# A decoder kernel on one core: where the last normalisation is done, and how products are stored and loaded at a stage boundary

## The chip, the cores and the metric

The kernel runs on one core of one Trainium2 chip. A core has five engines that each follow their own list of instructions: TensorE (PE; its weight loads are shown apart as PEld), VectorE (DVE), ScalarE (ACT), GpSimd (POOL) and SyncE (SP), which here only issues DMAs. They meet through semaphores. The metric is device time in microseconds; lower is better.

## The reference, cut to what matters

Two decoder layers on `x` (4 batches of 1024 rows by 256), each of attention, cross attention and a feed-forward part, with a layer norm after each:

```python
x = _layernorm(x + _L0_attn_ref(x, ...))                # self-attention, 16 heads of 16
x = _layernorm(x + _L0_xattn_ref(x, ctx_1024, ...))     # cross attention, 16 heads of 64 on 77 context rows
x = _layernorm(x + _L0_ffn_ref(x, ...))                 # quantised weights and activations
x = _layernorm(x + _L1_attn_ref(x, ...)) ...            # retention, warping, second feed-forward part

def _layernorm(x, axis=-1, eps=1e-05):
    m = jnp.mean(x, axis=axis, keepdims=True)
    v = jnp.var(x, axis=axis, keepdims=True)
    return (x - m) / jnp.sqrt(v + eps)
```

In cross attention the keys and values come from the 77 context rows of a batch (`w_kv`), the output is projected by `w_out`, a bias is added, and the result is scaled by `tanh(gate)`. Since the context is short, the kernel multiplies weights together first: for each batch and head it forms `G` = query weights times keys, and `VW` = values times output weights times tanh(gate), 77 rows of 256 for each of 16 heads, and one more row for the bias: 1233 rows per batch.

## The kernel before

The program is a sequence of stages, each a block of five instruction lists with a barrier at its end: no engine begins the next stage before every engine has ended this one. A DMA that has been issued does not hold the barrier; an instruction that waits does. All of `x` stays in SBUF as `env.X`, 32 tiles of 128 rows, 8 tiles per batch (`TB`). Three stages matter here.

**`stage_self_attention`.** A batch's end is: DVE adds the projection to `X` and makes the statistics (`output_stats`, two tiles at a time, into `mv`), GpSimd makes the factors from them (`roots`, four small instructions, lines 403 to 406), and ACT scales the 8 tiles in place (`normal`, line 500). For batches 0 to 2 this lies beside the next batch. For the last batch (B - 1 = 3) it stands at the end of the stage.

**`stage_cross_weights`.** A list of 86 jobs; job n is done by PE into PSUM bank n % 4, and copied out by DVE (n even, line 946) or ACT (n odd, line 942). First 2 jobs turn the context, 4 turn the query weights, 16 make keys and values (`kv`), 32 make `G`, and 32 make the products `VW` (`vw`). A `vw` job k is one head and two batches: jobs 0 to 15 are batches 0 and 1, jobs 16 to 31 batches 2 and 3. The products come out head by head with 77 rows, but cross attention wants them in chunks of 128 rows, so they go through DRAM: the copy writes slot k % 4 of `vws` (in `env.room`), SP stores it to `vw_d` (line 905), and the copy of job k + 4 waits until that store has landed. The products are read back into `env.VW` in two lots, by `load_vw` (lines 890 and 891; per batch one DMA of 9 chunks of 128 rows and one of the last 81): for batches 0 and 1 by ACT, right after its copy of job 21, and for batches 2 and 3 by SP at the end of the stage, once all stores have landed.

**`stage_cross_attention`.** 32 tiles n, one after the other. SP first issues the loads of the feed-forward weights (`f0_weights.load`, lines 1478 to 1480) into the same `env.room`. DVE begins with statistics of tiles 0 to 2 (line 1062); PE uses `VW` of batch n // 8 in `weigh` (line 1291) and waits there for its loads to have landed (`vw_in`).

Of the kernel before, what the change touches and what calls it, by code (L numbers as in the profile page):

```python
# [15 lines left out]
P = 128  # L16
# [4 lines left out]
TB = S // P  # L21
# [230 lines left out]
def stage_self_attention(nc, env, A):  # L252

    with ExitStack() as ctx:
# [17 lines left out]
        mv = sb("mv", [P, TB, 2])  # L272
# [48 lines left out]
        with nc.Block() as block:  # L321
# [57 lines left out]
            def _(pool):  # L379
# [61 lines left out]
                roots(B - 1)  # L441

            @block.scalar
            def _(act):
# [80 lines left out]
                for t in range(TB):  # L525
                    normal(B - 1, t)
# [313 lines left out]

class CrossRaw:
# [3 lines left out]
    def __init__(self, nc, ctx, env):  # L845
# [11 lines left out]
        self.vw_in = [sem(f"vw_in{b}") for b in range(B)]  # L857


def stage_cross_weights(nc, env, A):  # L860

    with ExitStack() as ctx:
# [10 lines left out]
        vws = env.room[0:KV, 0:8 * D].rearrange("p (k b c) -> p k b c", k=4, b=2)  # L873
        done, tanhed, bo_done, bo_out = (sem(n) for n in ("w_done", "w_tanhed", "w_bo_done", "w_bo_out"))
        vw_out = [sem(f"w_vw_out{k}") for k in range(4)]
        kept = [sem("w_kept_dve"), sem("w_kept_act")]
        ps = env.banks
        vw_d = nc.dram_tensor("vw_d", [B, HK + 1, D], F32, kind="Internal").ap()
# [4 lines left out]

        def load_vw(queue, b0, stored):

            for slot in vw_out:
                queue.wait_ge(slot, 16 * stored // 4)
            queue.wait_ge(bo_out, 16 * B)
            for b in range(b0, b0 + 2):
                queue.dma_start(env.VW[:, b, 0:KC - 1, :], vw_d[b, 0:(KC - 1) * P, :].rearrange("(k p) n -> p k n", p=P)).then_inc(raw.vw_in[b], 16)  # L890
                queue.dma_start(env.VW[0:HK + 1 - (KC - 1) * P, b, KC - 1, :], vw_d[b, (KC - 1) * P:, :]).then_inc(raw.vw_in[b], 16)

        with nc.Block() as block:
            @block.sync
            def _(sp):
# [4 lines left out]
                for n, (kind, at) in enumerate(JOBS):  # L900
                    if kind == "vw":
                        h, b = at
                        k = n - first["vw"]
                        sp.wait_ge(kept[n % 2], n // 2 + 1)
                        sp.dma_start(vw_d[b:b + 2, h * KV:(h + 1) * KV, :].rearrange("b k n -> k b n"), vws[:, k % 4, :, :]).then_inc(vw_out[k % 4], 16)
                load_vw(sp, 2, 2 * HX)

            def keep(engine, copy, parity):

                for n, (kind, at) in enumerate(JOBS):  # L910
# [13 lines left out]
                    else:  # L924
# [3 lines left out]
                        if k >= 4:  # L928

                            engine.wait_ge(vw_out[k % 4], 16 * (k // 4))  # L930
                        ins = copy(vws[:, k % 4, :, :], o[0:KV, :].rearrange("p (b n) -> p b n", b=2), tanh_gate[0:KV, :])
                    ins.then_inc(kept[parity], 1)
                    if n == first["vw"] + HX + 5:
                        load_vw(engine, 0, HX)
# [2025 lines left out]
```

## Time and profile before

| | us |
|---|---|
| median of 3 runs (2193.33 to 2197.42) | 2194.39 |
| the profiled execution | 2189.65 |
| its span, first to last instruction | 2187.9 |
| self-attention, to the first instruction behind its barrier | 0 to 677.24 |
| cross weights | 677.24 to 754.39 |
| cross attention begins with its tiles | 754.39 |
| PE busy | 1853.9 (85%) |
| DVE busy | 1604.1 (73%) |
| ACT busy | 1071.5 (49%) |
| POOL busy | 625.0 (29%) |

The busy shares are averages over stages with different limits. What the change is worth is read at the two barriers and in the jobs between them: which instruction ends last before a barrier, and what it waited for. The stretch from 655 to 775 us is therefore looked at row by row.

### The profile page before, as it was taken

The numbers are of one execution on the slowest core, as the hardware profiler recorded it, in microseconds if no ns is written. First come the engines' busy times: TensorE is split into PE (matmuls) and PEld (weight loads), VectorE is DVE, ScalarE is ACT, GpSimd is POOL, SyncE is SP. The second block draws the span as 40 slices with busy tenths as digits, with TensorE's granted clock in tenths as the row PEclk, the third lists the DMA queues.
The fourth block names the chain that finished last, engine by engine and source line by source line (L and its number), as shares of the span: only waits on it lengthen the run. The fifth ranks groups of instructions, "written<-read, shape, count | busy, mean of one in ns | idle before, by whom it ended". The sixth has DMA issues, their size and how long they took to land. (4 is left out here: it accounts for less than half of the span.)

```text
span 2187.9 us, 28819 instructions
## 1 busy us (share of the span) xinstructions
PE 1853.9 (85%) x8960; PEld 1074.6 (49%) x8960; DVE 1604.1 (73%) x4000; ACT 1071.5 (49%) x2744; POOL 625.0 (29%) x952
## 2 busy tenths in 40 slices
PE   6999999999997699999989989798897300699997
PEld 3354444544435366666744434575444100376675
DVE  3877868768743378888754888665888699699995
ACT  2466666667673265556623877342333300245443
POOL 5123232132110012112100450142323003367775
PEclk8899999999999799999989999899999555799999
DMA  8435154055010700000000000003001100000000
GB/s 187 86 58 89 30 85 84 9 98 85 2 59 20 228 2 1 1 1 1 1 1 0 0 0 0 20 0 94 1 18 30 25 0 21 16 15 15 15 16 20
DMA packets 57054, 78.53 MB, mean 36 GB/s; under 512 B 21332, under 2 KB 46283, under 8 KB 53195
## 3 DMA queue, kind: packets, MB, share of 16 engines
q1 hardware_dynamic: 52075, 73.83, 16.1%
q10 hardware_dynamic: 4832, 2.92, 0.5%
q8 instruction: 70, 1.15, 0.2%
q14 instruction: 77, 0.63, 0.1%
HBM read 49.28 MB, written 27.06 MB: 35 GB/s over the span
## 5 line engine op out<-in xcount | busy, mean ns | idle before, releaser
L554 DVE TENSOR_REDUCE nm<-banks 128x1 f32<-128x512 f32 (+3 forms) x608 | 368.8, 656 | 128.4 <-PE banks L750 103.3
L494 ACT ACTIVATE PT<-banks 128x512 f32<-128x512 f32 (+3 forms) x768 | 345.2, 493 | 189.6 <-PE banks L763 176.1
L1757 PE MATMUL banks<-XT,wguT 128*128 128x512 f32 x576 | 253.6, 603 | 8.5 <-ACT room L1749 5.0
L763 PE MATMUL banks<-Qs,XT 99*128 99x512 bf16 (+3 forms) x768 | 249.0, 331 | 10.4 <-ACT PT L494 10.1
L746 PE MATMUL banks<-XT,Qs 96*128 96x512 bf16 (+3 forms) x768 | 235.6, 338 | 20.3 <-DVE nm L554 11.0
L1208 ACT ACTIVATE Pr<-banks,nmx 128x77 f32<-128x77 f32 x512 | 159.0, 329 | 86.4 <-DVE nmx L1080 86.3
L426 POOL TENSOR_SCALAR_AFFINE_SELECT PT<-PT 128x512 f32<-128x512 f32 x128 | 81.3, 635 | 375.3 <-ACT PT L494 375.3
L1757 PEld LDWEIGHTS banks<-XT,wguT 128*128 128x128 f32 x576 | 111.3, 194 | 148.6 <-issue 133.3
L778 PE MATMUL banks<-PT,V 128*32 128x512 f32 (+3 forms) x1536 | 163.7, 498 | 0.0
L2609 PE MATMUL banks<-wguT,h_xqT 128*128 128x352 f32 x512 | 159.7, 465 | 0.1
L763 PEld LDWEIGHTS banks<-Qs,XT 99*128 99x128 bf16 x768 | 73.5, 98 | 172.9 <-ACT PT L494 121.8
L1257 PE MATMUL banks<-G,xnT 128*128 128x462 f32 (+1 forms) x384 | 150.8, 517 | 0.9 <-ACT xnT L1217 0.9
L1291 PE MATMUL banks<-VW,PrT 128*128 128x256 f32 (+1 forms) x640 | 143.6, 379 | 0.0
L2651 PE MATMUL banks<-ctx,path 77*128 77x256 bf16 x96 | 17.4, 294 | 146.2 <-PEq L54 142.5
L1291 PEld LDWEIGHTS banks<-VW,PrT 128*128 128x128 f32 (+1 forms) x640 | 119.2, 190 | 15.1
L2609 PEld LDWEIGHTS banks<-wguT,h_xqT 128*128 128x128 f32 x512 | 96.3, 193 | 49.8 <-issue 2.3
L1171 POOL TENSOR_TENSOR xvar<-xmv,eps 128x1 f32<-128x1 f32 x64 | 12.2, 190 | 342.4 <-DVE xmv L1065 177.0
L746 PEld LDWEIGHTS banks<-XT,Qs 96*128 96x128 bf16 x768 | 76.4, 100 | 65.4 <-DVE nm L554 32.7
L1208 ACT ACTIVATION_READ_ACCUMULATOR Pr<-banks,nmx 128x1 f32 x512 | 106.8, 209 | 0.0
L750 PE MATMUL banks<-mask_qk,identb 128*128 128x128 bf16 x512 | 102.5, 225 | 0.0
L2661 PE MATMUL banks<-wdT,h_hqT 128*128 128x256 f32 (+1 forms) x384 | 96.3, 393 | 2.4 <-ACT h_hqT L2703 2.4
L1859 PE MATMUL banks<-wdT,room 128*128 128x256 f32 x384 | 90.8, 388 | 4.0 <-DVE room L1809 3.4
(348 smaller groups left out, 3738.0 us busy)
## 6 DMA issues: line engine op xcount, KB each, us to landing
parts_d<-part SPq DMA_DIRECT2D x96, 128.0 KB, 2.4
Qs<-parts_d SPq DMA_DIRECT2D x96, 128.0 KB, 5.1
XT<-parts_d SPq DMA_DIRECT2D x16, 384.0 KB, 9.5
vw_d<-room SPq DMA_DIRECT2D x32, 154.0 KB
X<-in_x_dram SPq DMA_DIRECT2D x4, 1024.0 KB, 10.9
XT<-parts_d SPq DMA_DIRECT2D x16, 256.0 KB, 6.3
out_dram<-vt_xo SPq DMA_DIRECT2D x32, 128.0 KB, 1.7
D_d<-costs SPq DMA_DIRECT2D x4, 648.0 KB, 8.9
```

Source lines behind the costliest of these rows:

```text
L494: act.activation(PT[:, K % 3, h, 0:n], scores_at(G, k, h)[:, 0:n], ACT.Exp, scale=HD0 ** -0.5).then_inc(exp_done, 1)
L554: dve.tensor_reduce(out, a, AX.X, ALU.max, negate=True).then_inc(s_maxed, 1)
L746: mm = pe.matmul(o[:, a * stride:a * stride + k1 - k0], Qs[0:ROWS, G % NG, h, t * P:(t + 1) * P], Ks[0:ROWS, G % NG, h, k0:k1], start=True ...
L750: mm = pe.matmul(o[:, e - P:e], env.identb[:], env.mask_qk[:], start=False, stop=True, skip_group_check=True)
L763: mm = pe.matmul(o[:, 0:q1 - q0], Ks[0:ROWSM, G % NG, h, j * P:(j + 1) * P], Qs[0:ROWSM, G % NG, h, q0:q1], start=True, stop=True)
L778: mm = pe.matmul(psO[32 * h:32 * h + 32, q0 - 512 * c:512], V[:, (G // NG) % 2, j, GH * (G % NG) + h, :], PT[:, K % 3, h, 0:q1 - q0], star ...
L1208: ins = act.activation(Pr[:, u, h * KV:(h + 1) * KV], psS[:, u, k, (h - h0) * KV:(h - h0 + 1) * KV], ACT.Exp, bias=nmx[:, u, h:h + 1], acc ...
L1257: mm = pe.matmul(psS[:, u, k, 0:(h1 - h0) * KV], xnT[:, u, c, :], g, start=c == 0, stop=c == CH - 1)
L1291: mm = pe.matmul(psY[:, 0:D], PrT[0:w, u, c, :], v, start=c == 0, stop=c == KC - 1)
L1757: mm = pe.matmul(ps[:, m, :], env.wguT[:, c, k, m * P:(m + 1) * P], env.XT[:, c, BLK * b:BLK * b + BLK], start=c == 0, stop=c == CH - 1)
L2609: mm = pe.matmul(ps[:, 2 * k + half, 0:HALF], xqT[:, u, c, :], env.wguT[:, c, k, half * HALF:(half + 1) * HALF], start=c == 0, stop=c == C ...
L2661: mm = pe.matmul(ps[:, Y, 0:D], hqT[0:w, u, c, :], env.wdT[0:w, c, :], start=c == 0, stop=c == M1 - 1)
```

## The change

1. The last batch's normalisation leaves self-attention. `roots(B - 1)` and the 8 ACT instructions are taken out; `mv` becomes a buffer that outlives the stage (`env.cross_raw.mv`). In cross weights, where GpSimd had nothing, it makes the factors (4 instructions) and scales the 8 tiles itself (8 `tensor_scalar` of 128x256).
2. `vws` has 8 slots (`SLOTS_VW`) and not 4: the copy of job k waits for the store of job k - 8.
3. The products are loaded in pieces, 4 per batch (3 of 3 chunks, and the last 81 rows), all by SP. For batches 0 and 1 a piece is issued ahead of each store of jobs 20 to 27, and ahead of the first one SP waits for the stores of jobs 0 to 15.
4. The loads of batches 2 and 3 go to the start of cross attention, ahead of the feed-forward weights; SP waits there for all stores.

```diff
@@ stage_self_attention
-        mv = sb("mv", [P, TB, 2])
+        mv = env.cross_raw.mv
...
-                roots(B - 1)
...
-                for t in range(TB):
-                    normal(B - 1, t)
@@ CrossRaw
+SLOTS_VW, VW_PARTS, LOADS_FROM = 8, 4, 20
+    def load_vw(self, env, queue, b, part):
+        if part < 3:
+            chunks = slice(3 * part, 3 * part + 3)
+            queue.dma_start(env.VW[:, b, chunks, :], self.vw_d[b, 3 * part * P:(3 * part + 3) * P, :].rearrange("(k p) n -> p k n", p=P)).then_inc(self.vw_in[b], 16)
+        else:
+            queue.dma_start(env.VW[0:HK + 1 - (KC - 1) * P, b, KC - 1, :], self.vw_d[b, (KC - 1) * P:, :]).then_inc(self.vw_in[b], 16)
@@ stage_cross_weights, sync
+                        if k == LOADS_FROM:
+                            for slot in vw_out:
+                                sp.wait_ge(slot, 16 * HX // SLOTS_VW)
+                            sp.wait_ge(bo_out, 16 * B)
+                        if LOADS_FROM <= k < LOADS_FROM + 2 * VW_PARTS:
+                            raw.load_vw(env, sp, (k - LOADS_FROM) // VW_PARTS, (k - LOADS_FROM) % VW_PARTS)
                         sp.wait_ge(kept[n % 2], n // 2 + 1)
-                        sp.dma_start(vw_d[...], vws[:, k % 4, :, :]).then_inc(vw_out[k % 4], 16)
-                load_vw(sp, 2, 2 * HX)
+                        sp.dma_start(vw_d[...], vws[:, k % SLOTS_VW, :, :]).then_inc(vw_out[k % SLOTS_VW], 16)
@@ stage_cross_weights, gpsimd (new)
+                step.then(pool.tensor_tensor(var[:], raw.mv[:, :, 1], env.eps[:, 0:TB], ALU.add))
+                step.then(pool.tensor_tensor(rstd[:], var[:], env.mhalf[:, 0:TB], ALU.pow))
+                step.then(pool.tensor_tensor(shift[:], raw.mv[:, :, 0], rstd[:], ALU.mult))
+                step.then(pool.tensor_scalar(shift[:], shift[:], -1.0, None, ALU.mult))
+                for k in range(TB):
+                    x = env.X[:, TB * (B - 1) + k, :]
+                    pool.tensor_scalar(x, x, rstd[:, k:k + 1], shift[:, k:k + 1], ALU.mult, ALU.add).then_inc(normal, 1)
+                pool.wait_ge(normal, TB)
@@ stage_cross_weights, copies of DVE and ACT
-                        if k >= 4:
-                            engine.wait_ge(vw_out[k % 4], 16 * (k // 4))
+                        if k >= SLOTS_VW:
+                            engine.wait_ge(vw_out[k % SLOTS_VW], 16 * (k // SLOTS_VW))
...
-                    if n == first["vw"] + HX + 5:
-                        load_vw(engine, 0, HX)
@@ stage_cross_attention, sync
+                for slot in env.cross_raw.vw_out:
+                    sp.wait_ge(slot, 16 * 2 * HX // SLOTS_VW)
+                for b in (2, 3):
+                    for part in range(VW_PARTS):
+                        env.cross_raw.load_vw(env, sp, b, part)
                 env.f0_weights.load(sp, A)
...
-                            pe.wait_ge(env.cross_raw.vw_in[n // TB], 32)
+                            pe.wait_ge(env.cross_raw.vw_in[n // TB], 16 * VW_PARTS)
```

On ACT, from the end of self-attention to the end of cross weights, before (`PT` and `xT` are attention's own, `room` is the slots, `VW<-vw_d` the loads of products):

```order
L472 ACTIVATE xT<-banks,b_in 128x512 x4
L500 ACTIVATE X<-X,shift,rstd 128x256 x8
L321 UNCONDITIONAL_BRANCH
L936 UNCONDITIONAL_BRANCH
L939 ACTIVATE tanh_gate<-gate 128x1
L941 ACTIVATE ctx<-ctx,tanh_gate 1x256
L942 ACTIVATE cT<-banks 128x308
L942 ACTIVATE wqT<-banks 128x512 x2
L942 ACTIVATE kvT<-banks 128x308 x8
L942 ACTIVATE G<-banks 128x4x77 x16
L942 ACTIVATE room<-banks,tanh_gate 77x512 x11
L890 DMA VW<-vw_d 128x9x256
```

and now:

```order
L471 ACTIVATE xT<-banks,b_in 128x512 x4
L321 UNCONDITIONAL_BRANCH
L954 UNCONDITIONAL_BRANCH
L957 ACTIVATE tanh_gate<-gate 128x1
L959 ACTIVATE ctx<-ctx,tanh_gate 1x256
L960 ACTIVATE cT<-banks 128x308
L960 ACTIVATE wqT<-banks 128x512 x2
L960 ACTIVATE kvT<-banks 128x308 x8
L960 ACTIVATE G<-banks 128x4x77 x16
L960 ACTIVATE room<-banks,tanh_gate 77x512 x16
```

The 8 scalings ahead of the barrier are gone from ACT, and its 16 product copies stand in one row, with no load between them.

On SP, cross weights and the start of cross attention, before:

```order
L905 DMA vw_d<-room 77x2x256 x32
L890 DMA VW<-vw_d 128x9x256
L891 DMA VW<-vw_d 81x256
L890 DMA VW<-vw_d 128x9x256
L891 DMA VW<-vw_d 81x256
L893 UNCONDITIONAL_BRANCH
L1051 UNCONDITIONAL_BRANCH
L1478 DMA room<-in_L_ffn_w_gate_dram 128x6x256
```

and now, the first half of the pieces (four more like it follow up to the store of job 27):

```order
L913 DMA vw_d<-room 77x2x256 x20
L866 DMA VW<-vw_d 128x3x256
L913 DMA vw_d<-room 77x2x256
L866 DMA VW<-vw_d 128x3x256
L913 DMA vw_d<-room 77x2x256
L866 DMA VW<-vw_d 128x3x256
L913 DMA vw_d<-room 77x2x256
L868 DMA VW<-vw_d 81x256
L913 DMA vw_d<-room 77x2x256
L866 DMA VW<-vw_d 128x3x256
```

The four loads that stood between the last store and the barrier are behind it, and eight smaller ones, which were ACT's, stand between the stores of jobs 19 and 27.

On GpSimd, from the end of self-attention to the start of cross attention, now (before, the four instructions on `var`, `rstd` and `shift` stood ahead of the branch of line 321, and nothing stood between the two barriers):

```order
L426 AFFINE_SELECT PT<-PT 128x4x128 x21
L321 UNCONDITIONAL_BRANCH
L53 ISA x2
L916 UNCONDITIONAL_BRANCH
L919 TENSOR_TENSOR w_var<-x_mv,eps 128x8
L920 TENSOR_TENSOR w_rstd<-w_var,mhalf 128x8
L921 TENSOR_TENSOR w_shift<-x_mv,w_rstd 128x8
L922 TENSOR_SCALAR w_shift<-w_shift 128x8
L925 TENSOR_SCALAR X<-X,w_rstd,w_shift 128x256 x8
L895 UNCONDITIONAL_BRANCH
```

Twelve instructions have come to lie between the barriers on an engine that had none there.

## Rows read from the trace of the kernel before

**Rows 1.** Timeline about the first barrier: start, us, engine, work [idle before it <-releaser].

```profile
659.87 7.07 PE L711 MATMUL banks<-w_outT,xT 128*128 128x256 f32 x32
...
669.06 0.15 DVE L606 BATCH_NORM_AGGREGATE mv<-st 128x2 f32<-128x6 f32 x1
669.30 0.20 POOL L403 TENSOR_TENSOR var<-mv,eps 128x8 f32<-128x8 f32 x1 [13.57 <-DVE mv L606]
669.58 1.67 POOL L404 TENSOR_TENSOR rstd<-var,mhalf 128x8 f32<-128x8 f32 x1
...
671.61 0.24 POOL L406 TENSOR_SCALAR shift<-shift 128x8 f32<-128x8 f32 x1
671.89 4.04 ACT L500 ACTIVATE X<-X,shift,rstd 128x256 f32<-128x256 f32 x8 [10.99 <-POOL shift L406]
677.24 0.37 SPq L896 DMA_DIRECT2D XT<-in_L_xattn_w_out_dram  x1
...
677.28 1.26 PE L963 MATMUL banks<-ident,ctx 77*128 77x77 f32 x8 [10.35 <-PEq L54]
...
682.73 16.82 PE L970 MATMUL banks<-cT,XT 128*128 128x308 f32 x64 [0.78 <-ACT wqT L942]
```

**Rows 2.** Timeline of the product jobs.

```profile
712.09 3.91 PE L979 MATMUL banks<-XT,kvT 64*77 64x256 f32 x32 [0.61 <-ACT G L942]
...
713.96 33.34 SPq L905 DMA_DIRECT2D vw_d<-room  x32
...
716.34 0.75 DVE L946 TENSOR_SCALAR room<-banks,tanh_gate 77x512 f32<-77x512 f32 x1 [1.54 <-DMA vw_d<-room]
...
732.18 3.74 ACTq L891 DMA_DIRECT2D VW<-vw_d  x1
...
736.03 0.68 ACT L942 ACTIVATE room<-banks,tanh_gate 77x512 f32<-77x512 f32 x1 [4.87 <-issue]
...
743.25 0.68 ACT L942 ACTIVATE room<-banks,tanh_gate 77x512 f32<-77x512 f32 x1 [5.13 <-DMA vw_d<-room]
```

**Rows 3.** Groups of instructions by line in the stretch 712 to 747.5 us.

```profile
L946 DVE TENSOR_SCALAR room<-banks,tanh_gate 77x512 f32<-77x512 f32 x16 | 11.9, 747 | 22.8 <-DMA vw_d<-room 16.6 <-PE banks L979 6.1
L942 ACT ACTIVATE room<-banks,tanh_gate 77x512 f32<-77x512 f32 x16 | 10.9, 683 | 24.1 <-DMA vw_d<-room 17.8 <-issue 4.9 <-PE banks L979 1.5
```

**Rows 4.** Timeline about the second barrier, and PE's first use of the products.

```profile
749.92 0.39 SPq L890 DMA_DIRECT2D VW<-vw_d  x1
750.34 0.53 SPq L891 DMA_DIRECT2D VW<-vw_d  x1
750.92 0.38 SPq L890 DMA_DIRECT2D VW<-vw_d  x1
751.34 2.08 SPq L891 DMA_DIRECT2D VW<-vw_d  x1
754.39 0.40 SPq L1478 DMA_DIRECT2D room<-in_L_ffn_w_gate_dram  x1
...
774.93 3.40 PE L1291 MATMUL banks<-VW,PrT 128*128 128x256 f32 x15
```

**Rows 5.** Groups of GpSimd by line over the whole span, nearest to the new scaling.

```profile
L388 POOL TENSOR_TENSOR X<-X,b_out 128x2048 f32<-128x2048 f32 x4 | 18.1, 4527 | 0.0
L1400 POOL COPY X<-rt_xo 128x256 f32<-128x256 f32 x32 | 23.1, 761 | 0.0
L1400 POOL COPY X<-room 128x256 f32 x24 | 9.5, 396 | 16.5 <-DVE room L1383 16.5
L2445 POOL TENSOR_SCALAR room<-d_rows 128x270 bf16<-128x270 f32 x1 | 1.1, 1137 | 2.0 <-DVE d_rows L2510 2.0
```

**Rows 6.** Windows: us, PE, PEld, DVE, ACT, POOL busy (x), PEclk, DMA share, GB/s.

```profile
666.90:671.80 4.90, 0.04 (x1) 0.00 (x0) 2.04 (x8) 0.00 (x0) 2.26 (x4) 0.98 0.00 0
671.80:677.20 5.40, 0.00 (x0) 0.00 (x0) 0.00 (x0) 4.04 (x8) 0.05 (x1) 0.50 0.00 0
677.30:681.80 4.50, 4.50 (x24) 4.25 (x24) 1.83 (x3) 1.70 (x4) 0.00 (x0) 0.50 0.75 226
```

**Rows 7.** The page's DMA issues: the size of a store.

```profile
vw_d<-room SPq DMA_DIRECT2D x32, 154.0 KB
```

**Rows 8.** Windows with only stores (the first two), with stores and loads, with only loads.

```profile
715.00:717.00 2.00, 1.01 (x10) 0.55 (x7) 0.66 (x1) 0.00 (x0) 0.00 (x0) 1.00 0.69 212
718.00:730.00 12.00, 11.94 (x61) 7.27 (x60) 5.22 (x8) 4.78 (x7) 0.00 (x0) 0.86 0.61 186
734.00:740.00 6.00, 3.24 (x13) 2.05 (x14) 1.49 (x2) 1.37 (x2) 0.00 (x0) 0.70 1.04 355
760.00:764.00 4.00, 4.00 (x7) 1.79 (x6) 0.64 (x1) 1.63 (x11) 0.00 (x0) 0.53 1.10 352
```

**Rows 9.** PE's instructions with `VW`: min/median/max ns, first and last start in us.

```profile
L1291 PEld LDWEIGHTS banks<-VW,PrT x640: 186/190/193, 774.8 to 1104.1; 128*128 128x128 f32 x160
```

More of the change, by code:

```diff
@@ L857, in __init__ @@
         self.vw_in = [sem(f"vw_in{b}") for b in range(B)]
+        self.vw_out, self.bo_out = [sem(f"vw_out{k}") for k in range(SLOTS_VW)], sem("bo_out")
+        self.vw_d = nc.dram_tensor("vw_d", [B, HK + 1, D], F32, kind="Internal").ap()
+        self.mv = ctx.enter_context(nc.sbuf_tensor("x3_mv", [P, TB, 2], F32))
+    def load_vw(self, env, queue, b, part):
[4 more added lines that the diff above has]
+            queue.dma_start(env.VW[0:HK + 1 - (KC - 1) * P, b, KC - 1, :], self.vw_d[b, (KC - 1) * P:, :]).then_inc(self.vw_in[b], 16)
 def stage_cross_weights(nc, env, A):
@@ L872, in stage_cross_weights @@
         kvT = sb("kvT", [P, 2 * INNER // P, CK])
-        vws = env.room[0:KV, 0:8 * D].rearrange("p (k b c) -> p k b c", k=4, b=2)
-        done, tanhed, bo_done, bo_out = (sem(n) for n in ("w_done", "w_tanhed", "w_bo_done", "w_bo_out"))
-        vw_out = [sem(f"w_vw_out{k}") for k in range(4)]
+        vws = env.room[0:KV, 0:2 * SLOTS_VW * D].rearrange("p (k b c) -> p k b c", k=SLOTS_VW, b=2)
+        var, rstd, shift = (sb("w_" + n, [P, TB]) for n in ("var", "rstd", "shift"))
+        done, tanhed, bo_done, norm_step, normal = (sem(n) for n in ("w_done", "w_tanhed", "w_bo_done", "w_norm_step", "w_normal"))
+        vw_out, bo_out, vw_d = raw.vw_out, raw.bo_out, raw.vw_d
         kept = [sem("w_kept_dve"), sem("w_kept_act")]
         ps = env.banks
-        vw_d = nc.dram_tensor("vw_d", [B, HK + 1, D], F32, kind="Internal").ap()
         JOBS = ([("ctx", c) for c in range(CH)] + [("wq", m) for m in range(0, 8, 2)] + [("kv", m) for m in range(16)]
@@ L882, in stage_cross_weights @@
         first = {kind: min(n for n, j in enumerate(JOBS) if j[0] == kind) for kind in ("kv", "g", "vw")}
[L884 to L891, printed above, removed]
         with nc.Block() as block:
@@ L903, in _ @@
                         k = n - first["vw"]
-                        sp.wait_ge(kept[n % 2], n // 2 + 1)
-                        sp.dma_start(vw_d[b:b + 2, h * KV:(h + 1) * KV, :].rearrange("b k n -> k b n"), vws[:, k % 4, :, :]).then_inc(vw_out[k % 4], 16)
-                load_vw(sp, 2, 2 * HX)
+                        if k == LOADS_FROM:
[4 more added lines that the diff above has]
+                            raw.load_vw(env, sp, (k - LOADS_FROM) // VW_PARTS, (k - LOADS_FROM) % VW_PARTS)
+                        sp.wait_ge(kept[n % 2], n // 2 + 1)
+                        sp.dma_start(vw_d[b:b + 2, h * KV:(h + 1) * KV, :].rearrange("b k n -> k b n"),
+                                     vws[:, k % SLOTS_VW, :, :]).then_inc(vw_out[k % SLOTS_VW], 16)
+            @block.gpsimd
+            def _(pool):
+                step = Steps(pool, norm_step)
+                step.then(pool.tensor_tensor(var[:], raw.mv[:, :, 1], env.eps[:, 0:TB], ALU.add))
[6 more added lines that the diff above has]
+                pool.wait_ge(normal, TB)
             def keep(engine, copy, parity):
@@ L927, in keep @@
                             engine.wait_ge(tanhed, 1)
-                        if k >= 4:
-                            engine.wait_ge(vw_out[k % 4], 16 * (k // 4))
-                        ins = copy(vws[:, k % 4, :, :], o[0:KV, :].rearrange("p (b n) -> p b n", b=2), tanh_gate[0:KV, :])
+                        if k >= SLOTS_VW:
+                            engine.wait_ge(vw_out[k % SLOTS_VW], 16 * (k // SLOTS_VW))
+                        ins = copy(vws[:, k % SLOTS_VW, :, :], o[0:KV, :].rearrange("p (b n) -> p b n", b=2), tanh_gate[0:KV, :])
                     ins.then_inc(kept[parity], 1)
-                    if n == first["vw"] + HX + 5:
-                        load_vw(engine, 0, HX)
             @block.scalar
```

## The prediction

> **What bounds the kernel now.** Three views, in this order. First the timeline about the barrier that ends self-attention [rows 1]: the reader sees PE stop at 659.87 + 7.07 = 666.94, DVE end its last statistics at 669.06 + 0.15 = 669.21, and then only a chain: GpSimd's four small instructions (669.30 to 671.85) and eight scalings on ACT (671.89 to 675.93). The next stage begins at 677.24, 1.31 us after the last of them. Nothing else works in those 6.7 us, so they are on the path. Second the product jobs [rows 2] and their groups [rows 3]: in 35 us DVE works 11.9 us and ACT 10.9; they idle 16.6 and 17.8 us behind stores that have not landed, and ACT 4.9 us more in its own DMA issues (the last one took 3.74 us). The path is: copy, store, landing, copy of four jobs later. Third the second barrier [rows 4]: the last store has been issued by 713.96 + 33.34 = 747.30, SP then waits for it to land, issues four loads (749.92 to 751.34 + 2.08 = 753.42), and the next stage begins at 754.39, 0.97 us later. Every other engine is done by then. Behind this barrier the work is the same as before, so what is gained at it stays, unless a load arrives late.
>
> **Part 1, the normalisation.** Removed from the path: from DVE's end 669.21 to ACT's end 675.93 = 6.72 us, the barrier costing the same 1.3. PE, ACT and SP are done earlier than DVE, so DVE is the next to be waited for: -6.7 us, firm to 0.3. The work comes back on GpSimd between barriers: the four small ones 2.6 us [rows 1], and eight of 128x256, for which no row stands. From below 0.40 us each (a copy of that shape), from above 1.14 (a tensor_scalar of 270 columns, with bf16 output) [rows 5]; the add of 2048 columns at 4.53 us gives 0.57 per 256. I take 0.9, so 2.6 + 7.2 = 9.8 us, ended by about 681 of a stage that lasts some 65 us. It costs nothing: cover is the whole stage. Without that cover it would cost 9.8. Beside it DVE copies out of PSUM; if they slow each other it is on the six jobs before `kv`, where DVE works 1.7 us in all; I put that at 0 (up to +0.5).
>
> **A part of it that is not in the diff, the clock.** The granted clock is still full to 671.8, 4.9 us after PE stopped, then 0.50 until 681.8, through all of the turning jobs [rows 6]. Now PE resumes at about 669.21 + 1.35 = 670.6, before the point at which it fell. I expect it to stay at its upper level, 2.4 GHz. Turning took 682.73 - 677.28 = 5.45 us; of this PE works 4.5 at 0.50, which would be 2.3 at full speed, and what shows is partly the copies of 0.6 to 0.7 us behind it. I take -1.6, between 0 (it falls all the same) and -2.2.
>
> **Parts 2 and 3, the product jobs.** A store is 154 KB [rows 7] = 0.158 MB. Before, job k + 4 waits for store k: the first store was issued at 713.96 and its slot was written again at 716.34, so a store takes 2.38 us. With the copy (0.75) and little beside it four jobs take 3.2 to 3.3 us, 0.83 each: that is the wait that eight slots remove. What is late next? PE makes the first 8 jobs in 3.91 us, 0.49 each [rows 2], the copies 0.4. But the DMA: while four stores stood in line (715 to 717) it moved 212 GB/s at a share of 0.69; paced by slots (718 to 730) still 186 at 0.61; with loads it reaches 352 to 355 at 1.04 to 1.10 [rows 8]. I read 0.69 as the ceiling of these stores, so one takes 0.158 / 0.212 = 0.74 us, and eight slots gain only 0.09 us per job.
>
> The rule of the Trainium skill that speaks against the change is in "DMA: Bandwidth & Descriptors", section "Why a DMA increments its semaphore by 16 and not by 1": a DMA issued by SP is spread over the largest number of engines up to 16 that divides the slowest dimension of both sides; for 77 rows that is 11, and 11 / 16 = 0.69. By that rule, the trace agrees (0.69); were it not to hold here, the time would be that of the first rival below.
>
> Now the queue. The fixed part of a store is 2.38 - 0.74 = 1.64 us. With the DMA always supplied, store k lands at 713.96 + 1.64 + 0.74 (k + 1): store 15 at 727.4, store 19 at 730.4. SP has issued store 19 at about 725 (its copy needs only store 11, 724.5), waits for store 15 until 727.4, and issues pieces and stores by turns. Its wait starves nobody, since stores 16 to 19 are still in line. A full piece is 0.393 MB, at 352 GB/s 1.12 us, the short one 0.24. Store 23 has four pieces and four stores ahead of it or in it: 3 x 1.12 + 0.24 + 4 x 0.74 = 6.6, so it lands at 737.0. The copy of job 31 waits for just that one: + 0.7 = 737.7, issue 0.3: 738.0. SP must not get stuck: when much was outstanding, the fourth load took 2.08 us to issue on SP and 3.74 on ACT [rows 2, 4]. Here all pieces and the last 8 stores are outstanding together, so I add 1.5: the last store issued at 739.5 where it was 747.30: **-7.8 us**. Ends for the range: if stores can use the DMA as loads do (0.45 us), PE's 0.49 sets the pace, store 19 lands at 725.4, store 23 at 730.8, the last issue is at 732 to 733: -14.5. If stores gain nothing (0.83 each) and one issue sticks for 3.7 us: about 744.5, -2.8.
>
> **Part 4, the loads of batches 2 and 3.** Between the last store's issue and the next stage stood 754.39 - 747.30 = 7.1 us; of this 0.97 is the barrier. The wait and the loads go behind it: -6.1 us, firm to 0.3. SP there waits for the last store, issues eight pieces and then the feed-forward weights. These 2.52 + 2.36 MB at 352 GB/s are 14 us, begun some 7 us after the barrier when the stores have drained; their first user is DVE at tile 3 and PE at tile 16, tiles being 10.6 us ((1104.1 - 774.8) / 31) [rows 9]. PE's first use of `VW` is 20.5 us into the stage (774.93 - 754.39) [rows 4]; pieces of batch 0 land by 737. Nothing is late. PE pauses about 10 us ahead of cross attention as it did, so its first scores are at the lower clock again: 0, at best -2.
>
> **Sum.** -6.7 - 1.6 - 7.8 - 6.1 = -22.2 us. Against the profiled execution, 2189.65 (span 2187.9, 1.75 around it), that is 2167.5; this execution is 4.7 us under the median of the runs, 2194.39, from which it would be 2172.2. I say **2171**.
>
> **Rivals.**
> - *Stores are not capped at 0.69.* For it: the share reads 0.69 for 2 us only, and 355 GB/s was reached with stores in the mix. Against: twelve us at 0.61 with a store nearly always in line. Then the product jobs give 14.5 and the sum is -28.9: 2161 to 2166 by the two starting values, about 2164.
> - *The single queue throttles itself:* SP sticks in its issues, slots come free no sooner. For it: the two long issues. Against: pieces are a third of the size, and the DMA works on meanwhile. 2.8 in place of 7.8, and no clock gain: -15.6, about 2178.
> - *Slower.* On one queue each load might begin only once the store ahead has landed, and the reverse: sixteen turns of 1.64 us at jobs 20 to 27 are 26 us, so the last issue comes at 765.7 and not 747.3, 18.4 late, against 14.4 gained elsewhere: +4.0, 2198. It decides from 14 lost turns on (22.2 / 1.64 = 13.5). Against it: SP's own stores follow one another at 0.83 us though each takes 2.38 to land, so the queue overlaps.
> - *The change does not free the barrier:* GpSimd's scaling becomes what ends the stage. It has some 65 us and would need 8 us each, seven times its dearest near row. Only part 1 would then be left, 6.7 to 8.3: about 2187.
>
> **How the numbers follow.** My case 0.62, uncapped stores 0.14, throttled queue 0.16, slower 0.03, scaling-bound or an unseen loss that leaves nothing over 4.4 us 0.05. A difference of 0.2% (4.4 us) is what a measurement of this kernel can tell. So faster 0.93, same 0.04, slower 0.03. Range: the bounds add up to gains of 2.8 + 12.5 = 15.3 at the least and 14.5 + 2.2 + 13.1 = 29.8 at the most, which from the two starting values reaches from 2160 to 2179; I give 2162 to 2180, cut where only an extreme of every term would lead.
>
> **What would show it.** In the profile after: the first stage change about 6.7 us earlier; PEclk 1.00 in the turning jobs (if 0.50, that term is wrong); 12 GpSimd instructions ended within 12 us; waits of DVE and ACT for stores still there but smaller, DMA share about 0.69 in the first 20 stores (near 1 there: the first rival); the last store issued some 61 us behind PE's first instruction of the stage, where it was 70.0 (747.30 - 677.28); the barrier 1 us behind it; no wait of PE for `VW`. Wrong I would be if SP's issues sum to much over 10 us, or if PE waits at a first use of `VW`.

## The result, and the profile after

| | before | changed |
|---|---|---|
| median of 6 runs, us | 2194.8 (2191.85 to 2198.87) | 2174.1 (2166.07 to 2176.87) |
| ratio of the two, 95% interval | | 0.9899 (0.988 to 0.9918) |
| profiled execution, its span | 2189.65, 2187.9 | 2173.58, 2171.9 |

The change makes the kernel 1% faster, 20.7 us by the medians. The forecast was 2171 with 2162 to 2180. The two profiled executions differ by 16.0 us of span only, and the difference begins ahead of anything that was changed: PE's last projection of self-attention starts at 659.87 before [rows 1] and at 663.79 after. So stretches are compared here, each from an instruction to another.

About the first barrier of the changed kernel (timeline; start, us, engine, work, in brackets the idle time before and who ended it):

```profile
663.79 7.07 PE L708 MATMUL banks<-w_outT,xT 128*128 128x256 f32 x32
...
672.99 0.15 DVE L603 BATCH_NORM_AGGREGATE x_mv<-st 128x2 f32<-128x6 f32 x1
...
674.65 0.20 POOL L919 TENSOR_TENSOR w_var<-x_mv,eps 128x8 f32<-128x8 f32 x1 [15.00 <-POOLq L54]
674.66 0.72 PE L981 MATMUL banks<-ident,ctx 77*128 77x77 f32 x8 [3.80 <-PEq L54]
...
677.31 4.32 POOL L925 TENSOR_SCALAR X<-X,w_rstd,w_shift 128x256 f32<-128x256 f32 x8
...
678.88 18.78 PE L988 MATMUL banks<-cT,XT 128*128 128x308 f32 x64 [0.78 <-ACT wqT L960]
```

Set beside [rows 1]: from DVE's last statistics (673.14) to PE's first work it is 1.52 us, where it was 8.07. GpSimd's twelve instructions end at 681.63, some 7 us into the stage, beside PE. But the last row takes 18.78 us where it took 16.82 [rows 1]. The windows say why (us, then busy time of PE, PEld, DVE, ACT, POOL, granted clock, DMA share, GB/s):

```profile
674.60:678.80 4.20, 3.43 (x24) 3.06 (x24) 1.86 (x3) 2.33 (x5) 3.80 (x7) 0.67 0.69 207
678.90:683.00 4.10, 4.10 (x9) 2.80 (x10) 0.48 (x1) 0.00 (x0) 2.73 (x6) 0.52 0.10 35
714.00:720.00 6.00, 6.00 (x44) 3.79 (x43) 3.73 (x5) 2.92 (x5) 0.00 (x0) 1.00 0.72 227
```

The clock did not stay up: it fell while the turning jobs ran, and the first 4 us of `kv` went almost wholly at the lower level, 1.2 GHz. Before, it had fallen in the pause and the turning jobs bore it [rows 6].

The product jobs and the second barrier, SP, DVE and PE of the changed kernel:

```profile
710.18 20.28 PE L997 MATMUL banks<-XT,kvT 64*77 64x256 f32 x128 [0.61 <-ACT G L960]
712.05 13.08 SPq L913 DMA_DIRECT2D vw_d<-room  x20
725.47 0.45 SPq L866 DMA_DIRECT2D VW<-vw_d  x1
725.98 0.71 SPq L913 DMA_DIRECT2D vw_d<-room  x1
...
734.33 0.49 SPq L868 DMA_DIRECT2D VW<-vw_d  x1
734.86 2.76 SPq L913 DMA_DIRECT2D vw_d<-room  x5
738.63 0.43 DVE L1085 BATCH_NORM_STATS2 xst<-X 128x6 f32<-128x256 f32 x1 [3.80 <-PEq L54]
743.72 1.44 SPq L866 DMA_DIRECT2D VW<-vw_d  x3
...
758.98 4.48 PE L1314 MATMUL banks<-VW,PrT 128*128 128x256 f32 x20
```

and the groups of the copies in the stretch 710 to 737.7 us:

```profile
L964 DVE TENSOR_SCALAR room<-banks,tanh_gate 77x512 f32<-77x512 f32 x16 | 11.9, 746 | 13.3 <-DMA vw_d<-room 10.6 <-PE banks L997 2.3
L960 ACT ACTIVATE room<-banks,tanh_gate 77x512 f32<-77x512 f32 x16 | 10.9, 684 | 14.7 <-DMA vw_d<-room 11.8 <-PE banks L997 2.9
```

The last store is issued at 734.86 + 2.76 = 737.62, 27.4 us behind the first product job (before 35.2, [rows 2]), and the next stage begins 1.0 us later (before 7.2, [rows 4]). The waits of both copying engines for stores fell from 16.6 and 17.8 us [rows 3] to 10.6 and 11.8: smaller, but still the longest. PE's first use of `VW` comes 20.4 us into the stage (before 20.5); it waits for nothing there.

The stretches of every kernel, in us, each from its own profiled execution. a: DVE's last statistics to PE's first work of cross weights; b: that to the first `G` job; c: first product job to the end of the last store's issue; d: that to DVE's first work of cross attention; e: that to PE's first use of `VW`. The `G` jobs between b and c took 11.9 in all. The last column is all of it together.

| kernel | a | b | c | d | e | all |
|---|---|---|---|---|---|---|
| before | 8.1 | 22.9 | 35.2 | 7.2 | 20.5 | 105.7 |
| before, second execution | 8.1 | 22.6 | 36.2 | 7.3 | 21.5 | 107.6 |
| part 1 alone | 1.5 | 23.6 | 35.6 | 7.7 | 21.4 | 101.7 |
| 8 slots alone | 8.1 | 22.9 | 29.4 | 9.5 | 20.7 | 102.5 |
| part 4 alone | 8.1 | 22.9 | 36.1 | 1.0 | 21.6 | 101.5 |
| changed, but 4 slots | 1.5 | 23.6 | 35.5 | 1.0 | 21.5 | 95.0 |
| changed | 1.5 | 23.6 | 27.4 | 1.0 | 20.4 | 85.8 |
| changed, all loads behind the barrier | 1.5 | 23.6 | 23.3 | 1.0 | 20.6 | 82.0 |
| changed, PE busy in the pauses | 1.7 | 20.7 | 28.3 | 1.0 | 21.5 | 85.1 |
| both of the last two | 1.7 | 20.7 | 23.2 | 1.4 | 19.5 | 78.4 |

From the mean of the two executions of before, 106.6, to the changed kernel it is 20.8 us, near the 20.7 of the medians; from the first execution alone it is 19.9. Part of the spread is chance, and it is the clock's. Leaving the last kernel of the table aside, stretch e lies at 20.4 to 20.7 us in one group of executions and at 21.4 to 21.6 in another, and before itself is in both. In the middle of it PE pauses for some 3.5 us in every kernel, and in the second group the granted clock falls once more behind that pause. The 4.5 us behind it, in the changed kernel and in the changed kernel with 4 slots:

```profile
753.10:757.60 4.50, 4.50 (x20) 2.75 (x21) 2.23 (x4) 1.62 (x11) 0.00 (x0) 1.00 1.10 338
758.10:762.60 4.50, 4.50 (x13) 2.69 (x14) 1.58 (x3) 0.43 (x3) 0.00 (x0) 0.62 0.75 266
```

So a difference of 1 us in e is not to be put down to a change. From PE's last start of work with `VW` to the end, where all kernels do the same, executions take from 1081 to 1091 us, and there too the clock has a large part. The changed kernel and the one with all loads behind the barrier have the same 2956 matmuls there, but in the second PE is busy 8.5 us longer with them, at a granted 0.88 against 0.89, and the part takes 8.2 us longer:

```profile
1088.70:2171.90 1083.20, 839.84 (x2956) 502.73 (x2954) 829.51 (x2330) 441.16 (x700) 380.12 (x567) 0.89 0.06 16
1080.90:2172.30 1091.40, 848.35 (x2956) 507.30 (x2954) 829.50 (x2330) 440.87 (x700) 380.20 (x567) 0.88 0.06 15
```

### The profile page after: what moved, and what is told of

Same layout as the page of the kernel before. It is cut to its first block and busy times, and to the rows that moved or that the text cites. A ratio compares the mean times of both kernels' runs of the same rounds, so it can differ in the third digit from the quotient of the medians.

```text
span 2171.9 us, 28827 instructions
## 1 busy us (share of the span) xinstructions
PE 1849.6 (85%) x8960; PEld 1074.1 (49%) x8960; DVE 1602.3 (74%) x4000; ACT 1068.0 (49%) x2736; POOL 629.0 (29%) x960
## 5 line engine op out<-in xcount | busy, mean ns | idle before, releaser
L1194 POOL TENSOR_TENSOR xvar<-xmv,eps 128x1 f32<-128x1 f32 x64 | 12.2, 190 | 316.9 <-DVE xmv L1135 165.9
```

## Experiments on the parts

**Part 1 alone** (`e1_norm_only`). The kernel before, with

```diff
-                roots(B - 1)
-                for t in range(TB):
-                    normal(B - 1, t)
...
+            @block.gpsimd            # cross weights: four small instructions, then
+                for k in range(TB):
+                    pool.tensor_scalar(x, x, rstd[:, k:k + 1], shift[:, k:k + 1], ALU.mult, ALU.add)
```

> The kernel before with part 1 alone: the last batch's normalisation is done by GpSimd in cross weights; 4 slots and the loads as before. Theory (the chain behind DVE's last statistics is all that goes; the clock falls a few us later all the same, as in the profile of the changed kernel): 6.6 us off at the barrier, about nothing from the clock (-1.2 in the turning jobs, +1.9 in the first kv jobs), so 6 to 7 us faster than before, and the granted clock reads 0.50 for some 6 us inside the turning and kv jobs. Rival (the clock can stay up, and in the changed kernel it fell by chance of this execution): 1.00 throughout, and 8 to 9 us faster. A second rival (GpSimd's 12 instructions disturb DVE's copies): kv and G jobs longer than 29.4 us by more than the clock explains.

Measured: 2185.68 us (2183.31 to 2190.91), before 2195.54, ratio 0.9963 (0.9945 to 0.9981). Its windows over turning and `kv`:

```profile
670.60:675.00 4.40, 3.53 (x24) 3.19 (x25) 1.86 (x3) 2.33 (x5) 3.97 (x8) 0.65 0.69 212
675.00:680.00 5.00, 4.99 (x12) 3.46 (x13) 0.48 (x1) 0.43 (x1) 2.66 (x5) 0.62 0.07 24
680.00:685.00 5.00, 5.00 (x21) 3.64 (x20) 1.44 (x3) 0.85 (x2) 0.00 (x0) 1.00 0.00 0
```

The clock falls inside the jobs again (0.65, 0.62), and stretch b is 23.6 us as in the changed kernel, 0.7 to 1.0 more than before: the first theory. The `G` jobs are as long as before, so GpSimd disturbs nothing that shows.

Eight executions have this pause of 3.8 us ahead of the turning jobs: this one, the changed kernel, its runs with 4 slots and with all loads behind the barrier, and the four on the stores below. The clock fell in all eight. In seven stretch b is 23.6 us; in `e10_64_partitions` the fall came sooner and was over when `kv` began, `kv` took 16.82 us as before, and b is 22.4, a little under the 22.6 and 22.9 of before. The windows over its turning jobs and the start of its `kv`:

```profile
670.30:675.20 4.90, 4.14 (x24) 3.77 (x24) 1.86 (x3) 2.33 (x5) 4.55 (x9) 0.65 0.71 178
675.30:680.30 5.00, 5.00 (x20) 3.69 (x21) 0.96 (x2) 0.85 (x2) 1.99 (x4) 1.00 1.09 385
```

The stretch of part 1 alone gained 4 to 6 us; the median says 9.9, but its interval reaches down to 4.

**8 slots alone** (`e2_slots_only`).

```diff
-                        if k >= 4:
-                            engine.wait_ge(vw_out[k % 4], 16 * (k // 4))
+                        if k >= 8:
+                            engine.wait_ge(vw_out[k % 8], 16 * (k // 8))
...                                  # the slots themselves, the stores and the loads' waits likewise
```

> The kernel before with part 2 alone: 8 slots and not 4. Theory (stores are capped at 0.74 us each, so the slots buy 0.09 us per job while only stores run, and somewhat more beside the loads, which ACT still issues in two lots with its 4.9 us stall): the stretch from PE's first product job to the last store's issue, 35.2 us before, becomes 29 to 34; 2 to 6 us faster. Rival (the wait for slots was the whole cost of the jobs): 21 to 24 us for the stretch, 11 to 14 us faster.

Measured: 2188.77 us against 2195.54, ratio 0.9968 (0.9958 to 0.9978). Stretch c is 29.4 us, in the theory's range, far from the rival's 21 to 24. But d grew from 7.2 to 9.5: the stores run further behind, and SP still waits at the end until they have landed. What ACT's loads do there (timeline):

```profile
731.63 4.31 ACTq L891 DMA_DIRECT2D VW<-vw_d  x1
736.04 1.26 ACT L942 ACTIVATE room<-banks,tanh_gate 77x512 f32<-77x512 f32 x2 [8.30 <-DMA vw_d<-room]
736.77 5.39 PE L979 MATMUL banks<-XT,kvT 64*77 64x256 f32 x20 [6.87 <-ACT room L942]
```

ACT is held 4.31 us by the issue of a load of 81 rows, and behind it PE stands still for 6.87 us. The bracket names a store's landing for ACT's 8.30 us, but ACT's copy starts 0.1 us behind the end of that issue (735.94), and the four issues together take 6.9 of the 8.30. More slots can't help against that.

**Part 4 alone** (`e3_behind_only`).

```diff
-                load_vw(sp, 2, 2 * HX)
@@ stage_cross_attention, sync
+                for slot in raw.vw_out:
+                    sp.wait_ge(slot, 16 * 2 * HX // 4)
+                for b in range(2, 4): ...        # the same two loads per batch
                 env.f0_weights.load(sp, A)
```

> The kernel before with part 4 alone: the loads of batches 2 and 3 (whole, not in pieces) stand at the start of cross attention, ahead of the feed-forward weights; 4 slots, and ACT loads batches 0 and 1. Theory: the time from the last store's issue to the next stage's first instruction falls from 7.1 us to 1.0, nothing waits for the products or the weights later, 6 us faster. Rival (the loads were hidden by the feed-forward weights' place in the queue and now delay them): DVE waits at its first use of the weights at tile 3, and the gain is under 3 us.

Measured: 2185.78 us against 2195.54, ratio 0.9949 (0.9932 to 0.9966). d is 1.0, as the theory said; e is 21.6, about what the second execution of before has (the clock behind the pause of 3.5 us, above), so it is not a wait for weights.

**The changed kernel with 4 slots** (`e4_four_slots`): `SLOTS_VW, VW_PARTS, LOADS_FROM = 4, 4, 20`.

> The changed kernel with 4 slots again; all else as changed. Theory (once the pieces stand between the stores, a slot comes free only after a store that lies behind pieces, so eight slots are what the pieces need): two rounds of 4 jobs at some 9 us each (four pieces 3.6, four stores 3.0, 1.6 to land, a copy 0.7), so the stretch from the first product job to the last store's issue is 36 to 40 us where the changed kernel has 27.4; 9 to 12 us slower than the changed kernel. Rival (slots bring little, it was taking the loads from ACT and the barrier that paid): under 3 us slower than the changed kernel.

Measured: 2177.8 us against 2195.54, ratio 0.9925 (0.9901 to 0.995). Stretch c is 35.5 against 27.4 us, 8.0 more, and all of it together 9.1 more, of which 1.1 lies in e and is the clock's: the theory's direction and nearly its size (9 to 12), not the rival's. SP's last row (timeline), and DVE's copies (groups of the stretch 707.7 to 743.3 us):

```profile
736.38 6.83 SPq L913 DMA_DIRECT2D vw_d<-room  x5
```

```profile
L964 DVE TENSOR_SCALAR room<-banks,tanh_gate 77x512 f32<-77x512 f32 x16 | 11.9, 747 | 23.0 <-DMA vw_d<-room 20.3 <-PE banks L997 2.6
```

The last five stores take 6.83 us to go out, since each waits for a copy that waits for a store behind the pieces. DVE's wait for stores is 20.3 us, more than in the kernel before (16.6). So pieces in SP's queue are bearable only with slots to cover them, and slots bring 8 us with the pieces where they bring 4 us without. The parts alone add up to 14 us of 20.8 (106.6 less 101.7, 102.5 and 101.5), or, without e and its chance, to 15 of 20; the other 5 to 7 are what loads by SP and slots bring together. No run has the loads by SP (part 3) alone. With 4 slots they bring nothing in c (35.5, where parts 1 and 4 alone have 35.6 and 36.1); that with 8 slots they pay by sparing ACT its stall is likely from the rows above, but no run shows it by itself.

## Experiments on the ceiling of the stores

The prediction took 0.69 of the DMA as the stores' ceiling, and explained it by 77 rows going over 11 of 16 engines. Two runs separate the number of engines from the number of rows. They leave 13 or 11 of a head's 77 rows out of the stores, and `vw_d` is filled from `X` at the start of the stage instead:

```diff
-    sp.dma_start(vw_d[b:b + 2, h * KV:(h + 1) * KV, :]..., vws[:, k % SLOTS_VW, :, :])
+    sp.dma_start(vw_d[b:b + 2, h * KV:h * KV + 64, :]..., vws[0:64, k % SLOTS_VW, :, :])     # or 66
```

Each ran once; what they show is read from their traces.

> The changed kernel, but each product store carries 64 of the 77 rows (13 rows of each head are left out; vw_d is filled from x at the start of the stage, 5 MB of DMAs that end before the first store). Theory (77 rows can use 11 of the 16 DMA engines, 64 all of them): a store of 0.131 MB takes 0.37 us at 350 GB/s, so PE's 0.49 sets the pace of the first 20 jobs, they move some 267 GB/s, and the DMA share may pass 0.69 in narrow windows. To be read beside the run with 66 rows. Rival (what caps stores is the landing or the memory, not the spread): the same pace as with 66 rows.

> The same as the run with 64 rows, but each store carries 66 of the 77 rows (11 left out), two rows more. Theory (66 rows are spread over 11 engines as 77 are): 0.135 MB at 212 GB/s is 0.64 us, the first 20 jobs go at 0.64 us each, DMA share at 0.69 at most. Rival: the same pace as with 64 rows, within 3% for the bytes.

Windows of the run with 64 rows, while stores stand in line:

```profile
709.00:715.00 6.00, 6.00 (x47) 3.95 (x42) 3.50 (x5) 3.23 (x5) 0.00 (x0) 1.00 0.94 192
```

and with 66 rows:

```profile
710.00:716.00 6.00, 6.00 (x47) 3.87 (x44) 3.89 (x6) 3.56 (x6) 0.00 (x0) 1.00 0.70 198
```

The spread is real: the share is 0.94 with 64 rows and 0.70 with 66. But the rate is the same, 192 and 198 GB/s. The engines of the 64-row stores are occupied and move no more. So something else is the ceiling, and the theory fell. Of the Trainium skill's rule that the prediction named ("DMA: Bandwidth & Descriptors", "Why a DMA increments its semaphore by 16 and not by 1") the trace bears out the spread itself; that the spread set the rate was the prediction's own step, and it was wrong. The 64-row run is even slower in stretch c (28.6 us, against 26.5 for 66 rows).

**Where the source lies.** Two more runs store the same 131 KB into the same place, from 128 partitions or from 64 (the source is `G`, the target a tensor that nobody reads; the products themselves are not stored, and `vw_d` is filled from `X`). Each ran once:

```diff
+    sp.dma_start(dump[k], G_flat[:, k * D:(k + 1) * D])                                       # 128 partitions x 1 KB
+    sp.dma_start(dump[k].rearrange("(t p) n -> p t n", t=2), G_flat[0:64, ...])               # 64 partitions x 2 x 1 KB
```

> The changed kernel, but each of the 32 stores carries 128 partitions of 1 KB from G (131 KB, as much as the store of 64 rows of two batches) into a DRAM tensor that nobody reads; the products themselves are not stored and vw_d is filled from x. Asked: what holds the stores at 195 to 230 GB/s, since 64 rows showed a DMA share of 0.96 and moved no more than 66 rows at 0.71. Theory A (it is the partitions that the source lies in: 64 partitions are half of SBUF's way out): 128 partitions move 300 GB/s or more while stores stand in line, and PE's 0.49 us sets the pace of the jobs, so 267 GB/s or the like with gaps. Theory B (DRAM takes no more writes than that, or 1 KB packets of stores cost more): 195 to 230 GB/s again, share near 1. To be read beside the run with 64 partitions.

> The same as the run with 128 partitions, but the 131 KB of a store come from 64 partitions, two rows of 1 KB each, into the same place (products not stored, vw_d filled from x). Theories A and B both: 195 to 200 GB/s at a share of 0.96, as with 64 product rows; anything else would say that the place in DRAM matters.

While stores stand in line, from 128 partitions (window):

```profile
718.00:722.00 4.00, 3.22 (x27) 2.65 (x29) 3.05 (x5) 2.73 (x4) 0.00 (x0) 1.00 0.80 265
```

and SP's issues there (timeline):

```profile
717.62 3.89 SPq L919 DMA_DIRECT2D dump<-G  x8
```

from 64 partitions:

```profile
716.00:722.00 6.00, 6.00 (x37) 4.16 (x35) 3.07 (x5) 3.21 (x5) 0.00 (x0) 1.00 0.92 197
```

From 128 partitions the stores move 265 GB/s at a share of 0.80. That is one store each 0.49 us (0.131 MB per 0.49 us is 267), the pace of PE's jobs and also of SP's issues one behind the other (3.89 / 8). From 64 partitions they stay at 197 at 0.92, with this target as with `vw_d`. Theory A holds: it is the partitions that the source lies in. DRAM takes more, and 1 KB packets of stores do too. The ceiling of 128 partitions does not show, since PE and SP hand over no more than these 267.

The Trainium skill has this in "SBUF — State Buffer", section "Door 1: The DMA port swizzle": a transfer's rate depends on how many of SBUF's 16 ports its partitions reach, and partitions 0 to 63 reach eight of them, with an asymptote of some 218 GB/s. The trace agrees: 192 and 197 GB/s from 64 partitions, 198 from 66, and 227 from the kernel's own 77, whose last 13 lie beyond partition 63. Worked out per store it is plainer: 0.131 MB at 192 and 0.135 MB at 198 are both 0.68 us, 0.158 MB at 227 is 0.70. The rows beyond the first 64 cost next to nothing.

## Experiments on the next bound

**All loads behind the barrier** (`e7_all_behind`). The changed kernel with

```diff
-                        if LOADS_FROM <= k < LOADS_FROM + 2 * VW_PARTS:
-                            raw.load_vw(env, sp, (k - LOADS_FROM) // VW_PARTS, (k - LOADS_FROM) % VW_PARTS)
@@ stage_cross_attention, sync
+                sp.wait_ge(env.cross_raw.bo_out, 16 * B)
-                for b in (2, 3):
+                for b in range(B):
```

> The changed kernel with all sixteen pieces at the start of cross attention, none among the stores. Theory (the pieces of batches 0 and 1 delay the stores behind them in the one queue, and so the copies of jobs 28 to 31): store 23 lands at 1.64 + 24 x 0.74 = 19.4 us behind the first store's issue, the last store is issued at 20.5 where the changed kernel has 25.6: 5 us faster than the changed kernel. Batch 0's pieces then land some 10 us after the barrier and PE first uses them at 20, so PE has no wait. Rival (the products of batch 0 now arrive late): PE waits at its first use of VW for 3 us or more, and the kernel is no faster than the changed one.

SP's stores, and the first and the last pieces of 384 rows (timeline):

```profile
708.16 21.47 SPq L907 DMA_DIRECT2D vw_d<-room  x32
732.54 1.44 SPq L866 DMA_DIRECT2D VW<-vw_d  x3
...
740.89 3.50 SPq L866 DMA_DIRECT2D VW<-vw_d  x3
```

Measured: 2169.65 us (2166.96 to 2176.17), before 2195.17, ratio 0.9886 (0.9867 to 0.9905). All 32 stores go out in 21.47 us, the last 23.3 behind the first job where the changed kernel has 27.4: 4.1 of the 5 that were expected. PE's first use of `VW` comes 20.6 us into the stage and has no wait, though the first piece is issued only 2 us after the barrier. By whole runs this can't be told from the changed kernel: the ratios to before, 0.9886 and 0.9899, overlap, and of the two profiled executions this one is 0.4 us the longer (2172.3 against 2171.9 of span), since its clock cost it 8 us later on, as shown above.

**PE busy in the pauses** (`e8_busy_gaps`). Useless transposes of the identity at three places, 24, 52 and 14 of them:

```diff
+                for i in range(24):      # end of self-attention; 52 at the end of cross weights, 14 ahead of the first scores
+                    pe.transpose(banks[:, 6, (i % 4) * P:(i % 4 + 1) * P], env.ident[:], env.ident[:])
```

> The changed kernel with PE given useless transposes of the identity into unused places in the pauses: 24 at the end of self-attention, 52 at the end of cross weights, 14 at the start of cross attention. Theory (it is the pause ahead of the turning jobs and the pause ahead of the first scores that lower the clock): the granted clock reads 1.00 through turning, kv and the first scores; turning and kv together take 20.5 us where the changed kernel has 23.6 (674.66 to 698.26), first scores 5.2 where it has 7.0; 4 to 5 us faster than the changed kernel. Rival (the low activity of small transposes lowers it whatever the pause): the clock falls in the same places, no gain, or 1 us lost where the last transposes hold the barrier.

Its windows over turning and `kv`, and behind the second barrier:

```profile
670.60:690.30 19.70, 18.92 (x88) 14.32 (x88) 5.69 (x11) 5.31 (x12) 6.62 (x12) 1.00 0.16 54
732.50:736.00 3.50, 3.03 (x16) 2.63 (x16) 2.44 (x9) 0.42 (x2) 1.56 (x4) 0.60 0.61 214
736.00:740.00 4.00, 3.56 (x5) 1.83 (x6) 0.20 (x2) 0.38 (x2) 0.74 (x2) 0.50 0.49 158
```

Measured: 2170.55 us, before 2195.17, ratio 0.9884 (0.9868 to 0.9901). Half of the theory holds. With PE busy until 669.25 the clock stays at 1.00 through turning and `kv`, and stretch b falls from 23.6 to 20.7 us. So the turning jobs do not lower it by themselves; it takes the pause ahead of them. At the second barrier the 52 transposes ended at 729.14, PE was idle for 3.37 us, and the clock fell all the same (0.60, 0.50). Of the 2.9 us of stretch b only 0.7 is left over the whole stretch (85.1 against 85.8): c is 0.9 longer, which no run explains, and e 1.1, where the clock falls once more behind PE's pause.

**Both** (`e11_behind_busy`), with 38 transposes at the end of cross weights and not 52.

> The changed kernel with all sixteen pieces at the start of cross attention, and PE given useless transposes: 24 at the end of self-attention, 38 at the end of cross weights (sized to end about when the last store is issued), 14 at the start of cross attention. Theory: the 4 us of the run with all pieces behind the barrier and the 2.9 us of turning and kv at full clock add up; in the earlier run with transposes the clock fell at the second barrier because PE was idle 3.4 us there, with this sizing it is idle 1 to 2 us and the first scores run at full clock (some 2 us more). From DVE's last statistics to PE's first use of VW: 82.0 us with all pieces behind, 77 here; 25 to 30 us faster than before. Rival (the clock falls at the second barrier whatever PE does): 79 us, and the granted clock reads 0.50 in the first scores.

PE's rows (timeline) about the second barrier:

```profile
723.61 4.37 PE L997 MATMUL banks<-ident 128*128 128x128 f32 x38
728.70 1.72 PE L1327 MATMUL banks<-ident 128*128 128x128 f32 x14 [0.73 <-PEq L54]
...
732.22 4.41 PE L1279 MATMUL banks<-G,xnT 128*128 128x462 f32 x12 [0.90 <-ACT xnT L1239]
```

and its window over the first scores:

```profile
732.20:736.60 4.40, 4.38 (x14) 2.47 (x14) 1.40 (x3) 1.85 (x13) 0.74 (x2) 1.00 0.94 302
```

The same in the changed kernel, first PE's row (timeline), then the window:

```profile
742.37 7.02 PE L1280 MATMUL banks<-G,xnT 128*128 128x462 f32 x12 [0.90 <-ACT xnT L1240]
```

```profile
742.30:749.40 7.10, 7.03 (x14) 3.56 (x14) 1.28 (x2) 2.29 (x16) 0.74 (x2) 0.62 0.59 187
```

Measured: 2167.77 us (2166.14 to 2169.51), before 2192.0, ratio 0.9893 (0.9876 to 0.9909). With 0.73 us idle at the barrier the clock stays at 1.00 and the first scores take 4.41 us, where the changed kernel has 7.02 at a granted 0.62. The whole stretch is 78.4 us against 85.8; 77 was expected. Part of this is given back: the clock falls later in the same stage (stretch e is shorter by 0.9 only), and the 38 transposes ended 0.6 us behind the last store's issue, in d. By whole runs this version can't be told from the changed kernel: the ratios to before, 0.9893 and 0.9899, overlap, and the two were not timed in one series. By its stretch it is 7.5 us ahead, and so I would take it, or the version with only the loads moved, which needs no useless work.

**The kernel before, once more** (`before_again`).

> The kernel before once more, for a second profiled execution. Asked: medians of all parts alone lie 8 to 10 us under before, though their stretches account for 4 to 6. Theory (the first profiled execution of before, 2189.65, was a fast one, and most are slower outside the stretch of the change): this execution is 3 to 8 us longer, the stretch from DVE's last statistics to the first use of VW is 105.7 again within 1 us. Rival (the stretch itself varies): the difference lies in it.

Measured: 2191.59 us, 1.9 above the first profiled execution. The stretch is 1.8 us longer (c and e 1.0 each); self-attention ended 2.6 us later, and what follows the stretch was 2.4 shorter. So the execution was not the 3 to 8 us longer that the theory wanted, and the stretch itself varies by 2 us, nearer to the rival. Why the medians of parts 1 and 4 alone lie 9.8 to 9.9 us under before, when their stretches account for 4 to 6, stays open. Their intervals reach to 4 and 7 us, and both profiled executions of before (2189.65 and 2191.59) lie below that series' median of before, 2195.54.

## Why the forecast held, and which step did not

The sum was 22.2 us, the medians say 20.7. Step by step, the changed against the first execution of before, where the stretch gives 19.9; the 2.3 us between 22.2 and 19.9 are one term, the clock. The measured 2174.1 lies 3.1 us above the 2171, on the side to which that term points. Term by term:

- *The normalisation*: 6.7 forecast, 6.55 measured (8.07 to 1.52). The barrier costs 1.5 us behind DVE, not 1.3. GpSimd's scaling takes 0.54 us per tile, not the 0.9 that was taken; it lies beside PE and costs nothing.
- *The clock*: this step failed. It put "-1.6, between 0 (it falls all the same) and -2.2". PE's turning jobs became 1.2 us shorter (5.45 to 4.22), but `kv` 2.0 longer (16.82 to 18.78), so the term is +0.7, outside its own bounds. The step took the moment at which the clock fell before as a line that had to be crossed; what the trace of after shows is that after a pause of 3.8 us and 1.3 us of turning jobs it fell too, only later, into jobs that PE bounds. The runs with part 1 alone and with PE kept busy show both sides of it: 23.6 us with the pause, 20.7 without. It fell in all eight executions with this pause; what that costs varies, from +0.7 in seven to -0.5 us in one (`e10_64_partitions`, above).
- *The product jobs*: 7.8 forecast, 7.8 measured (35.2 to 27.4). The first piece goes out 13.42 us behind the first store (727.4 - 713.96 = 13.4 forecast), the last store 25.57 (25.5 forecast). The added 1.5 us for SP's issues is near what shows (copies end at 735.68, the last issue 1.94 later), but not as the one long issue that it was taken from: SP works through a row of short ones, none above 1.06 us. The ceiling's size was somewhat low (212 GB/s taken, 227 measured), and its cause was wrong: not the 11 engines but the partitions of the source. The forecast came from the row and not from the cause, which is why it stood; a redesign built on the cause would not have paid: the stores of 64 rows, on 16 engines, moved no more per second and took 2.1 us longer in stretch c than those of 66.
- *The second barrier*: 6.1 forecast, 6.2 measured (7.17 to 1.01). No use of `VW` came late.
- *The rivals*: uncapped stores fell by the rate (227 GB/s over the 6 us while they stand in line). The throttled queue fell by stretch c. The slower one, where loads and stores would take turns, fell too: its 16 turns would have been 26 us, and the eight pieces cost 4.1 in all, as the run without them shows. That GpSimd would hold the barrier fell: it ended 56 us ahead of it.
- *The range*: its sums of 12.5 and 13.1 us take the 0.3 us of doubt of parts 1 and 4 once and not twice; with both it is 12.2 and 13.4, and the ends stay at 2160 and 2179.

## What to carry to other kernels

Read at each barrier what ends last and what it hands over: here 6.5 and 6.2 us came from two tails that no other engine needed at that place, and both gains arrived whole. When a ring of buffers waits for DMAs, ask what else lies in the same queue: by the stretch, 8 slots brought 4 us alone and 8 us with loads between the stores, and taking those loads away brought 4 more. A ceiling read from a row may be used as a number, but its cause has to be tested before one designs around it.

## What the runs showed of the hardware

- The rate of a store to DRAM hung on the partitions of its source: 197 GB/s from 64, 265 (no more was handed over) from 128, at the same bytes and target. The DMA share did not show this: it read 0.94 and 0.70 at the same 192 to 198 GB/s.
- Issuing a load of 81 rows held ACT for up to 4.31 us when two larger loads were outstanding ahead of it; SP's pieces of 384 rows went out in 0.44 to 0.51 us each with stores between them. Small pieces alone are no remedy: with 16 of them one behind the other (`e7_all_behind`) the last five of 384 rows took 0.94 to 1.90 us each.
- The granted clock fell to its lower level (1.2 GHz) after the pause of 3.8 us of PE at the first barrier in eight executions of eight, 0.6 to 1.4 us after PE had resumed, and after one of 3.37 us; it did not after 0.73 and 1.35 us between transposes. The length of a pause does not decide it alone: behind PE's pause of 3.5 to 3.8 us inside cross attention it fell in nine of fourteen executions and stayed up in five, which had 3.5 us.
